# Conditioned transformer chain: values of eight heads at a time, a ring of sixteen transposed exponentials, and another order on every engine

### Which function is being tuned?

```python
# L0: two modulated layers, norm over the whole 256x256 tile
out = silu(scale * _layer_norm(x, gamma, beta) + shift)
out = out @ W_in + b_in
out = silu(scale * _layer_norm(out, gamma, beta) + shift)
x = out @ W_out + b_out + x
# L1: attention with 16 heads of 16, a bias of (16, 256, 256) per element, and a feed-forward block of 1024
x = _ln(x) * (1.0 + scale) + shift
scores = einsum('bhqd,bhkd->bhqk', q / sqrt(HEAD_DIM), k) + attention_bias
scores = where(src_mask, -inf, scores)
probs = softmax(scores, axis=-1)
ctx = einsum('bhqk,bhkd->bhqd', probs, v)
x = x + (ctx @ Wo + bo)
h = _ln(x) * g2 + beta2
x = x + _gelu2(h @ W1 + b1) @ W2 + b2
# L2: one of 8 experts per element, 1024 hidden columns
h = gelu(x @ Wi[e] + bi[e])
y = _layernorm(h @ Wo[e] + bo[e] + x) * g[e] + be[e]
# L3: stencils of first and second order along both axes
x = maximum(y + df(y, A_grid, B_grid) * dt, 0.0)
```

### What does the change do?

`PROBS_T` goes from 8 to 16, so each head has its own slot for its transposed exponentials. `values` now takes eight heads in one call, so it is called twice per pass and not four times. The lists of TensorE, ScalarE, VectorE, GpSimd and the DMA queue are in a new order, and the PSUM banks `G0` to `G2` go to other uses; the matrix product with `w_out` and the first part of the expert's first layer move from the start of a pass to the end of the pass before. The number of matmuls, activations and element-wise operations stays. Between the projection and the feed-forward block, the list of TensorE now has `w_in` ahead of the projection, three transposes and `w_v` behind it, and `scores(1)` behind the transposes of `xn2`. On VectorE the moments of `h1` now stand ahead of the sum `x2`, and `logits(3, 1)` and the second variance stand between the moments of `x2` and its normalisation.

```diff
+PROBS_T = 16
 TWO_PI = 2.0 * math.pi
...
-        def values(pe, g):
-
-            for k in range(CH):
-                for j in range(HEADS_PER_GROUP):
-                    h = HEADS_PER_GROUP * g + j
-                    last = pe.matmul(C[32 * j:32 * (j + 1), g // 2, :], v[:, k, h * 32:(h + 1) * 32], probsT[:, h % PROBS_T, k, :],
-                                     start=g % 2 == 0 and k == 0, stop=g % 2 == 1 and k == CH - 1)
+        def values(pe, a):
+
+            for g in (2 * a, 2 * a + 1):
+                for k in range(CH):
+                    for j in range(HEADS_PER_GROUP):
+                        h = HEADS_PER_GROUP * g + j
+                        last = pe.matmul(C[32 * j:32 * (j + 1), a, :], v[:, k, h * 32:(h + 1) * 32], probsT[:, h % PROBS_T, k, :],
+                                         start=g % 2 == 0 and k == 0, stop=g % 2 == 1 and k == CH - 1)
             return last
...
+            if front is not None:
+                feature_major(pe, G[2], w_in, gate).then_inc(mm1_done, 1)
+                settle(pe, act1_ready, 1)
...
+            if tail is not None:
+                residual(pe, G[0]).then_inc(residual_done, 1)
...
+            if tail is not None:
                 pe.wait_ge(attnT_ready, 1)
-                projection(pe, G[2]).then_inc(proj_done, 1)
+                projection(pe, G[0]).then_inc(proj_done, 1)
                 settle(pe, attnT_ready, 1)
             if attention is not None:
-                row_major(pe, G[1], x1T, w_v).then_inc(v_done, 1)
                 pe.wait_ge(exp_done, 1)
                 transposes(pe, ST[0], probs[:, 0, :, :]).then_inc(probsT_done, 1)
-            if front is not None:
-                pe.wait_ge(act1_ready, 1)
-            if tail is not None:
-                pe.wait_ge(proj_read, 1)
-            if front is not None:
-                feature_major(pe, G[2], w_in, gate).then_inc(mm1_done, 1)
-                settle(pe, act1_ready, 1)
-            if tail is not None:
-                settle(pe, proj_read, 1)
-                pe.wait_ge(xn2_ready, 1)
-                transposes(pe, G[0], xn2).then_inc(hT_done, 1)
-                settle(pe, xn2_ready, 1)
-            if attention is not None:
                 pe.wait_ge(exp_done, 2)
                 transposes(pe, ST[1], probs[:, 1, :, :]).then_inc(probsT_done, 1)
                 pe.wait_ge(exp_done, 3)
                 transposes(pe, ST[2], probs[:, 2, :, :]).then_inc(probsT_done, 1)
-                pe.wait_ge(exp_done, 4)
-                transposes(pe, ST[3], probs[:, 3, :, :]).then_inc(probsT_done, 1)
...
             if front is not None:
                 pe.wait_ge(moments2_ready, 1)
                 pe.matmul(G[2][:, 0, 0:2], mean_w[:, :], stat4[:, 2:4], start=True, stop=True).then_inc(stats2_done, 1)
                 settle(pe, moments2_ready, 1)
...
+                pe.wait_ge(proj_read, 1)
+            if attention is not None:
+                row_major(pe, G[0], x1T, w_v).then_inc(v_done, 1)
+            if tail is not None:
+                settle(pe, proj_read, 1)
+            if attention is not None:
+                pe.wait_ge(exp_done, 4)
+                transposes(pe, ST[3], probs[:, 3, :, :]).then_inc(probsT_done, 1)
+            if tail is not None:
+                pe.wait_ge(xn2_ready, 1)
+                transposes(pe, G[2], xn2).then_inc(hT_done, 1)
+                settle(pe, xn2_ready, 1)
+            if attention is not None:
+                pe.wait_ge(probsT_ready, 1)
+                scores(pe, 1).then_inc(scores_done, 1)
+            if tail is not None:
+                pe.wait_ge(hT_ready, 1)
+                hidden_part(pe, G[2], w_ff1, hT, 0).then_inc(ff1_done, 1)
+                settle(pe, hT_ready, 1)
...
+            if front is not None:
+                act.wait_ge(mm1_done, 1)
+                affine(act, h1, G[2], None, cols[:, C_BIN:C_BIN + CH]).then_inc(h1_ready, 1)
+                settle(act, mm1_done, 1)
...
-                dve.wait_ge(proj_done, 1)
-                dve.tensor_tensor(out=x2[:, :, :], in0=G[2][:, :, :], in1=rows[:, B_O:B_O + 1, :].to_broadcast([P, CH, DIM]), op=ALU.add).then_inc(proj_read, 1)
-                settle(dve, proj_done, 1)
-                dve.drain()
-                layer_moments(dve, x2, 1, 1e-5).then_inc(var4_ready, 1)
-            if attention is not None:
                 dve.wait_ge(bias_masked, 4)
                 logits(dve, 3, 0).then_inc(logits_ready, 1)
-            if tail is not None:
-                dve.wait_ge(rstd4_ready, 1)
-                normalise(dve, xn2, x2, 1).then_inc(xn2_ready, 1)
-                settle(dve, rstd4_ready, 1)
-            if attention is not None:
-                logits(dve, 3, 1).then_inc(logits_ready, 1)
...
+            if last is not None:
+                dve.wait_ge(rstd5_ready, 1)
+                normalise(dve, y, y, 2).then_inc(y_ready, 1)
+                settle(dve, rstd5_ready, 1)
             if front is not None:
                 dve.wait_ge(h1_ready, 1)
                 partition_moments(dve, h1, 1).then_inc(moments2_ready, 1)
                 settle(dve, h1_ready, 1)
...
+            if tail is not None:
+                dve.wait_ge(proj_done, 1)
+                dve.tensor_tensor(out=x2[:, :, :], in0=G[0][:, :, :], in1=rows[:, B_O:B_O + 1, :].to_broadcast([P, CH, DIM]), op=ALU.add).then_inc(proj_read, 1)
+                settle(dve, proj_done, 1)
+                dve.drain()
+                layer_moments(dve, x2, 1, 1e-5).then_inc(var4_ready, 1)
+            if attention is not None:
+                logits(dve, 3, 1).then_inc(logits_ready, 1)
             if front is not None:
                 dve.wait_ge(stats2_done, 1)
                 dve.tensor_copy(stat2[:, 3, :], G[2][:, 0, 0:2])
                 global_variance(dve, 1).then_inc(var2_ready, 1)
                 settle(dve, stats2_done, 1)
-            if attention is not None:
+            if tail is not None:
+                dve.wait_ge(rstd4_ready, 1)
+                normalise(dve, xn2, x2, 1).then_inc(xn2_ready, 1)
+                settle(dve, rstd4_ready, 1)
...
```

More of the change, by code:

```diff
@@ L437, in sync_body @@
                 settle(sp, bias_free0, 1)
+                sp.wait_ge(bias_free1, 1)
+                sp.dma_start(bias[:, 1, :, :, :], side("fside", attention, 3)).then_inc(bias_loaded3, 16)
+                settle(sp, bias_free1, 1)
+            if last is not None:
+                sp.wait_ge(ex1_free, 1)
+            if tail is not None:
+                one = expert_of(sp, tail)
+                sp.dma_start(w_ex1[:, :, :], d["L2_cond_Wi"][one, :, :].rearrange("a (c p) n -> p (a c) n", p=P)).then_inc(ex1_loaded, 16)
+            if last is not None:
+                settle(sp, ex1_free, 1)
+            if front is not None:
+                sp.dma_start(mask_u8[:, :, :], chunked("mask", front)).then_inc(mask_loaded, 16)
             if last is not None:
@@ L498, in tensor_body @@
                 hidden_part(pe, G[2], w_ex1, x3T, 3).then_inc(ex1_done, 1)
-            if tail is not None:
-                pe.wait_ge(probsT_ready, 3)
-                scores(pe, 3).then_inc(scores_done, 1)
+            if attention is not None:
+                pe.wait_ge(x1T_ready, 1)
+                feature_major(pe, G[1], w_k, x1T).then_inc(k_done, 1)
+                settle(pe, x1T_ready, 1)
+            if last is not None:
+                pe.wait_ge(ex_hidden_ready, 3)
+            if front is not None:
+                pe.wait_ge(moments1_ready, 1)
+                pe.matmul(G[2][:, 0, 0:2], mean_w[:, :], stat4[:, 0:2], start=True, stop=True).then_inc(stats1_done, 1)
+                settle(pe, moments1_ready, 1)
             if last is not None:
@@ L547, in tensor_body @@
                 settle(pe, exp_done, 16)
-                values(pe, 2)
+            if last is not None:
+                output_part(pe, G[0], w_ex2, 1, 1).then_inc(ex2_done, 1)
+            if tail is not None:
                 pe.wait_ge(probsT_ready, 4)
-                values(pe, 3)
+            if attention is not None:
+                pe.wait_ge(k_ready, 1)
+                pe.wait_ge(q_ready, 1)
+                scores(pe, 0).then_inc(scores_done, 1)
+                settle(pe, k_ready, 1)
+            if tail is not None:
+                pe.wait_ge(probsT_ready, 4)
+                values(pe, 1)
                 settle(pe, probsT_ready, 4)
@@ L576, in tensor_body @@
                 settle(pe, act1_ready, 1)
+            if attention is not None:
+                settle(pe, q_ready, 2)
+            if last is not None:
+                pe.wait_ge(ex2_read, 1)
             if tail is not None:
-                settle(pe, proj_read, 1)
-                pe.wait_ge(xn2_ready, 1)
-                transposes(pe, G[0], xn2).then_inc(hT_done, 1)
-                settle(pe, xn2_ready, 1)
+                residual(pe, G[0]).then_inc(residual_done, 1)
+            if last is not None:
+                settle(pe, ex2_read, 1)
```

(178 more changed lines are left out.)

537 lines of the change are left out of this document (183 added, 354 removed).

### Where does the old version spend its time?

The page is one execution under the profiler, slowest core; times in us unless marked ns, Lnnn a source line. Parts: engine busy times, 40 slices in busy tenths (PEclk is TensorE's granted clock), DMA queues, the critical chain, the costliest instruction groups (busy, mean ns, idle before and its releaser), DMA issues.

```text
span 2050.3 us, 42793 instructions
## 1 busy us (share of the span) xinstructions
PE 1932.4 (94%) x13144; PEld 1590.1 (78%) x13144; DVE 1422.6 (69%) x4517; ACT 1416.1 (69%) x3717; POOL 1462.9 (71%) x1194
## 2 busy tenths in 40 slices
PE   4699999999999999999999999999999999999985
PEld 4478888878888888888887887888878788788764
DVE  3776777777677767777777766876777777676542
ACT  1477767776777777776777677677777677767761
POOL 0556777787777788777778777778877777887763
PEclk9799999999999999999999999999999999999998
DMA  6243333333233433334333323343332433333330
GB/s 202 94 144 110 115 127 139 127 123 134 88 145 119 147 122 121 123 104 138 128 127 132 125 99 134 119 147 127 120 124 98 142 124 128 136 120 103 120 116 11
DMA packets 113031, 251.28 MB, mean 123 GB/s; under 512 B 19426, under 2 KB 83170, under 8 KB 96610
## 3 DMA queue, kind: packets, MB, share of 16 engines
q1 hardware_dynamic: 109506, 246.64, 34.6%
q10 hardware_dynamic: 3488, 4.19, 0.6%
HBM read 242.42 MB, written 8.39 MB: 122 GB/s over the span
## 4 chain that ended last, share of the span: by engine, by line
POOL 40%; issue 29%; POOLq 26%; PE 2%; DVE 2%; DVEq 1%; DMA 0%; ACT 0%; SPq 0%
POOL bias L394 23%; POOL x_bias L400 4%; POOLq L1132 3%; POOL rstdB L389 3%; POOLq L1155 3%; POOL x L400 3%; POOL y L1104 3%; POOLq L1157 2%; POOLq L1159 2%; POOLq L1114 2%; POOLq L1116 2%; POOLq L1108 2%; POOL prod L397 2%; POOLq L1141 2%; POOLq L1112 2%
## 5 line engine op out<-in xcount | busy, mean ns | idle before, releaser
L394 POOL TENSOR_TENSOR bias<-mask_far,bias 128x512 f32<-128x512 f32 x512 | 694.3, 1376 | 28.6 <-POOLq L176 22.8
L289 ACT ACTIVATE probs<-probs,neg_max 128x256 f32<-128x256 f32 x1024 | 509.1, 498 | 229.1 <-DVE neg_max L352 226.9
L352 DVE CUSTOM_DVE_ANT_0 probs<-ST,bias 128x256 f32<-128x256 f32 x1024 | 382.5, 418 | 159.2 <-PE ST L236 152.9
L200 PE MATMUL ST<-ident,probs 128*128 128x128 f32 x2048 | 277.9, 274 | 2.9 <-ACT probs L289 2.9
L397 POOL TENSOR_TENSOR prod<-coef,y 128x512 f32<-128x512 f32 x192 | 252.9, 1317 | 28.6 <-issue 10.4
L200 PEld LDWEIGHTS ST<-ident,probs 128*128 128x128 f32 x2048 | 243.3, 142 | 33.8 <-ACT probs L289 5.2
L228 PE MATMUL G<-w_ff,hidden 128*128 128x256 f32 x1024 | 241.3, 385 | 0.0
L222 PE MATMUL G<-hT,w_ex 128*128 128x256 f32 x1024 | 236.7, 379 | 0.8 <-ACT hT L659 0.8
L222 PE MATMUL G<-hT,w_ff 128*128 128x256 f32 x1024 | 231.0, 384 | 5.6 <-ACT hT L282 1.1
L228 PE MATMUL G<-w_ex,hidden 128*128 128x256 f32 x1024 | 234.6, 382 | 0.0
L222 PEld LDWEIGHTS G<-hT,w_ff 128*128 128x128 f32 x1024 | 193.0, 191 | 38.4 <-ACT hT L282 13.2
(11 more groups left out here) (168 smaller groups left out, 3589.5 us busy)
## 6 DMA issues: line engine op xcount, KB each, us to landing
bias<-in_fside SPq DMA_DIRECT2D x128, 1024.0 KB, 4.9
w_ex<-in_L_cond_Wi SPq DMA_DIRECT2D x32, 1024.0 KB, 6.6
w_ex<-in_L_cond_Wo SPq DMA_DIRECT2D x32, 1024.0 KB, 8.5
ex_rows<-in_ex_rows SPq DMA_DIRECT2D x32, 384.0 KB, 4.5
xT<-in_xT SPq DMA_DIRECT2D x32, 256.0 KB, 2.7
x<-in_x SPq DMA_DIRECT2D x32, 256.0 KB, 2.7
out<-res SPq DMA_DIRECT2D x32, 256.0 KB, 2.2
w_ff<-in_L_cond_W ACTq DMA_DIRECT2D x2, 1024.0 KB, 11.4
```

Source lines behind the costliest of these rows:

```text
L200: last = pe.transpose(dst[:, c, r * P:(r + 1) * P], src[:, r, c * P:(c + 1) * P], ident[:, :])
L289: return act.activation(p, p, ACT.Exp, scale=-1.0, bias=neg_max[:, h % 2, r, h:h + 1], accum_out=denom[:, r, column(h):column(h) + 1])
L352: return dve.tensor_tensor_reduce(out=probs[:, h % RING, r, :], in0=ST[h % HEADS_PER_GROUP][:, r, :], in1=bias[:, h // HEADS_PER_GROUP % B ...
L394: return pool.tensor_tensor(out=t, in0=mask_far[:, :, :], in1=t, op=ALU.subtract)
```

### How fast was the old version?

| | |
|---|---|
| time, median of 3 runs (lowest to highest) | 2053.85 us (2053.46 to 2053.95) |
| the profiled execution: own time, span | 2052.13 us, 2050.3 us |
| TensorE matmul busy | 1932.4 us, 94% |
| VectorE, ScalarE, GpSimd busy | 1422.6, 1416.1, 1462.9 us (69%, 69%, 71%) |
| mean granted TensorE clock | 0.988 |
| moved by DMA | 251.28 MB, mean 123 GB/s |

### What did the forecast say?

TensorE, busy 392.39 of 400 us, was taken as the bound. New waits of 1.8 us less 1.15 less 0.2 gave 0.45 us more a pass, 13 us over some 30 passes: 2067 us, range 2032 to 2095 us.

### What happened to the run time?

The kernel now needs 2.6% more time.

The changed kernel takes 2106.37 us (2104.51 to 2106.61) against 2053.65 us for the kernel before on the same chip: a ratio of 1.0255, with a 95% interval of 1.024 to 1.027. It is slower by 53 us, four times the 13 us that were forecast, and above the range of 2032 to 2095 us. The profiled execution has a span of 2104.8 us, against 2050.3 us.

A forecast was written before the change was run, and what follows sets the result against it.

The forecast's parts named there:

- the change can remove the 0.47 us ahead of the inverse rows: On TensorE, the 0.47 us wait ahead of the inverse rows can go, since the next element's scores now stand there.
- The sum: Per pass: 1.8 us of waits less 1.15 less 0.2, about 0.45 us more; 13 us over some 30 passes.
- can add another wait: The other engines' fixed order can add another wait; no size was given.
- Around 1.8 us of waits between projection and feed-forward: Around the feed-forward's input, TensorE waits 0.5 + 0.6 + 0.4 + 0.3 = 1.8 us, against 1.15 us in the whole pass before.
- The moments of `h1`: On VectorE, now ahead of x2, they were estimated to end 0.6 us behind the projection.
- the old chain: From VectorE's start of x2 to TensorE's transposes of xn2: 4.4 us, of which 0.53 us were not covered.
- The logits and the variance put into the middle: On VectorE, in the middle of the chain from x2 to xn2, they add an estimated 0.4 us.
- the copy to `hT`: In the feed-forward, only scores(1) now covers this copy, which leaves an estimated 0.3 us of wait.
- The joined call saves 0.2 us a pass: On TensorE's value matmuls, two calls of 1.07 us become one of 1.93 us, saving about 0.2 us.
- The other engines are at most 77% busy, so none becomes the bound itself: Engines other than TensorE are at most 77% busy, so none of them was expected to become the bound.

### Why the kernel became slower, and why the prediction was too small

**The main cause.** TensorE waits 1.49 us in every pass for `inv_wide`, the spread reciprocals of the first eight heads. Over the whole run TensorE's idle time for it is 43.7 us, against 14.9 us before (for the transposes of the other half). In the new lists TensorE wants it near the start of the pass, ahead of `scores(3)`, while VectorE still makes it last in the pass before. Moving those two copies ahead of VectorE's wait for GpSimd, with nothing else changed, takes the kernel from 2106.4 to 2056.3 us, 50 of the 53 us.

**What makes it late** are three things in a row. VectorE first idles 2.57 us for the last stencil term of GpSimd: with that term 1.3 us sooner the kernel took 2069.3 us. It then does 5.1 us of work, from 1022.74 to 1027.88 us, most of it work that TensorE needs less: with both this wait and the stencil's end put behind the copies the kernel took 2039.9 us. And the copies collide with GpSimd's bias mask, which stretches them from 0.40 to 1.46 us: exchanged with the relu ahead of them they run before the mask, and the kernel took 2059.9 us. The savings do not add up, since each shortens or ends the same wait. Apart from the relu, the work between wait and copies was not tried by itself.

**The step that failed: "the change can remove the 0.47 us ahead of the inverse rows", with no term for the other call.** What was forecast did happen, and the wait ahead of `inverse_rows(1)`, the transposes for the last eight heads, is gone. But there are two calls. The other one, for the first eight heads, had no wait before: VectorE ended its copies at 1061.31 us and TensorE came to them at 1067.80 us, a margin of 6.5 us. The sum put this call at nothing without looking at that margin; it only said that the fixed order "can add another wait". The margin became a wait of 1.49 us, so 8 us were lost. The list of TensorE took 5.0 of them: the call now starts 2.1 us ahead of `scores(3)`, and started 2.9 us behind it before. VectorE took the other 3 us: without the wait `scores(3)` would start at 1030.00 us, and the copies end 0.7 us ahead of that, where they ended 3.6 us ahead before.

**"Around 1.8 us of waits between projection and feed-forward": wrong by 1.1 us, too high.** The prediction saw the whole loss in this place. There are 0.39 us ahead of a transpose and 0.33 us ahead of `scores(1)`, 0.7 us in all. The moments of `h1` did push the sum `x2` behind the projection, by 0.54 us (1054.51 to 1055.05 us), as forecast (0.6 us). But the chain from there to the transposes of `xn2` took 3.83 us and not 4.39 us (1055.05 to 1058.88 us). The small `varB` operation took 0.85 us in the chain of before and 0.17 us here; the prediction had carried the old chain over with it. The logits and the variance put into the middle fitted into the time of GpSimd's reciprocal root and cost next to nothing. Nor did the copy to `hT` leave a wait.

**"The joined call saves 0.2 us a pass": about true of the matmuls, false of the kernel.** One call takes 1.93 us and two take 2.14 us; over the whole run these matmuls were busy for 125.7 us, against 130.8 us, which is 0.16 us a pass. But with ring of sixteen and joined call alone in the old order the kernel took 2079.1 us, 1.2% slower: the separate first call had covered ScalarE's last copy, and waits of 0.74 and 0.79 us appeared. The ring alone took 2053.9 us, no change. In the new order other matmuls stand in that place, and 0.33 us of such waits are left.

**"The other engines are at most 77% busy, so none becomes the bound itself": true and of no use.** VectorE is 75% busy in the changed kernel and makes TensorE wait all the same. It idled 2.57 us for GpSimd and then had 5.1 us of work in front of the piece that mattered.

**The sum.** Forecast were 0.45 us more a pass; measured are 1.37 us (60.25 to 61.62 us), 42.4 us over 31 passes. The waits account for it: 2.5 us a pass against 1.0 us, less 0.16 us of matmuls, are 1.3 us. The direction came true by luck. With the 0.7 us measured between projection and feed-forward in place of the 1.8 us, the prediction's own sum (0.7 less 1.15 less 0.2) gives a pass 0.65 us shorter and about 2034 us, a faster kernel. It was slower for the wait that the sum did not have.

**The two ends.** Another 12 us lie at both ends, for which the prediction had no term: 6.7 us until the last heads of the first element are copied (TensorE waits 4.26 us ahead of a `scores(0)` there), and 5.4 us in the last passes (5.75 us for `xn2`, where it was 3.75 us). From 95 to 130 us TensorE's granted clock averages 0.78, so it was partly at the lower level of 1.2 GHz. In the kernel before it was 1.00 there, the level of 2.4 GHz. In the 35 us ahead of that TensorE was busy for 20.4 us, and for 23.1 us in the kernel before. The span less 31 passes is 11 to 12 us longer than before in every kernel with the new order, also in the one that took 2039.9 us. No run took them apart, so their cause is not shown.

### What carries over to other kernels?

In a pipeline with one fixed list per engine, price a new order by the margins: for each semaphore, when the producer is done and when the consumer comes to it. A move that makes a consumer earlier is safe only by that margin, and an engine's busy share says nothing of it. On an engine that others wait for, put short producers ahead of any wait for a third engine; here one such move was worth 50 us. A call that looks split without need may be what covers a copy, so look at what stands directly behind it before joining it.

### What did the runs show of the hardware?

A copy from SBUF to SBUF on VectorE of 128x128 elements took 212 to 260 ns in the steady passes of the kernel before, and up to 1320 ns in the changed kernel, as these rows for `inv_wide` show (shortest, median and longest in ns; the kernel before, then the changed one):

```profile
L374 DVE COPY inv_wide<-inv x38: 212/226/260, 637.7 to 1182.0; 128x128 f32<-128x128 f32 x38
```

```profile
L375 DVE COPY inv_wide<-inv x38: 220/229/1320, 611.7 to 1167.9; 128x128 f32<-128x128 f32 x38
```

What differs is what GpSimd does meanwhile. In the changed kernel the pair of copies took 1.46 us beside a mask of GpSimd. With the relu behind them and not ahead of them they ran before the mask, and took 0.40 us. Other operations that read SBUF alone also differ in their mean between the kernel before and the changed one: `half_w` 647 and 1189 ns, the normalisation of `x0` 434 and 1333 ns. No run moved these by themselves. The logits, which read one operand from PSUM, stayed at 418 and 419 ns. VectorE's busy time rose by 149 us, with the same instructions, while GpSimd's mask stayed at 1376 and 1390 ns.

The Trainium skill says in "SBUF — State Buffer", section "Who interferes with whom", that VectorE's two-port mode, which a copy or a tensor-scalar operation can enter, contends with GpSimd for a shared pair of ports, that the one that comes second is blocked for the whole of the other's instruction, and that an instruction with at most one SBUF input outside that mode does not contend. The traces agree: the pair of copies, 0.40 us undisturbed, began at 1027.88 us, GpSimd's mask at 1027.99 us, and the pair ended at 1029.34 us, 0.08 us behind the mask; the logits kept their length. No run shows which mode the copies were in. So a duration of such an operation read from one place in one trace may hold beside that neighbour only.
